# Own instruction orders for the prologue and batch 0 of a transformer block

## The diff under test

The prologue and batch 0 become one sequence with strings of its own on all five engines. Weight steps (I, J, A), the first batch's transposes (X) and the FFN weights' preparation (I) are ordinary steps among the others; the counters for banks and halves run on from them, in place of a second bookkeeping for the prologue. Later batches keep their strings. SyncE loads x pair 1 before Wk. In a string a prime means one batch earlier than the step's usual one; L, K, H, B, X, G, W and D usually belong to the next batch, R on VectorE is the residual after O. On PE: I0 to I2 are dummy products (22, 11 and 21 in place of 22, 13 and 14), J the transposes of a weight, I4 the FFN weights' column means. On ACT: J0 copies Wq's transpose, I0 is the choice of the FFN matrix, I1 and I2 prepare Wo, I3 to I5 the FFN weights, J1 loads the table of exp, H normalises x, W writes the turned x to DRAM and D reads it back, X makes its high half, P that of the probabilities. On DVE: L and K are x's statistics, M the masked maximum, Q turns the probabilities, B turns x.

```diff
+    PE_FIRST = """I0 J0 I1 J1 J2 A0 X0' X1' I2 G0' G1' X2' A1 S0 S1 X3' S2 S3 G2' G3' I4 V0 S4 S5 S6 V1 S7 O0 V2 O1 V3 O2
+        O3 Y0 G0 G1 O4 O5"""
+    ACT_FIRST = """J0 I0 H0' H1' A0 X0' X1' I1 H2' I2 G0' G1' X2' H3' A1 J1 X3' E0 E1 I3 E2 I4 E3 G2' G3' H0 H1 H2 H3 E4 W0
+        E5 P0 I5 P1 V0 V1 E6 D0 O0 P2 P3 E7 V2 O1 V3 O2 X0 X1 O3 X2 P4 Y0 P5 G0 X3 O4"""
+    DVE_FIRST = """L0' K0' I0 L1' K1' J1 J2 L2' I1 K2' A0 X0' X1' I2 L3' K3' J3 G0' G1' X2' L0 M0 L1 M1 L2 A1 X3' M2 Q0 I3
+        K0 K1 M3 Q1 L3 Q2 K2 Q3 G2' G3' I4 K3 B0 B1 M4 B2 B3 M5 Q4 Q5 M6 V0 I5 V1 M7 R0 Q6 V2 Q7 R1 V3
+        X0 X1 R2 R3 G0 Y0 X2 X3 G1 R4"""
+    POOL_FIRST = """L0' L1' L2' L3' L0 L1 L2 L3 P0 P1 C0 P2 P3 C1 C2 C3 P4 P5 C4"""
+    SP_FIRST = """I0 A0' A1' A2' A3' P0 P1 Q0 Q1 P2 Q2 P3 A0 Q3 A1 A2"""
     PE_ORDER = """S0 S1 Y1' G2' S2 G3' S3 O6' O7' S4 S5 F0' V0 Y2' F1' Y3' S6 O0 V1 V2 S7 O1 F2' V3 F3' Y0 O2 O3 O4 G0 G1
         O5"""
...
-    PE_BEFORE = "D22 W0 W1 D13 A0 X0 X1 D14 W2 G0 G1 X2 X3 A1 G2 G3"
-    ACT_BEFORE = "B0 W0 H0 H1 A0 X0 X1 J0 H2 H3 G0 J1 G1 X2 X3 A1 G2 G3 E0 U0"
-    DVE_BEFORE = "B0 L0 L1 W1 B1 L2 L3 A0 X0 X1 W2 J0 G0 G1 X2 X3 A1 G2 G3"
+    WARM = (22, 11, 21)
...
             load_x(Batch(0, 0), 0)
-            sp.dma_start(wk[:, :, :], Wk.rearrange("(k p) n -> p k n", p=PART)).then_inc(wk_loaded, 16)
             load_x(Batch(0, 0), 1)
+            weight(wk, Wk, wk_loaded)
...
-            sequence(0, PE_ORDER)
+            sequence(0, PE_FIRST)
             for s in range(1, B - 1):
                 sequence(s, PE_ORDER)
```

More of the change, by code:

```diff
@@ L90, in sandwich_block_kernel @@
     SP_LAST = """P2 Z0' Q2 Z1' Z2' Z3' Z0 Z1 Z2 Z3 Z4"""
-    PE_BEFORE = "D22 W0 W1 D13 A0 X0 X1 D14 W2 G0 G1 X2 X3 A1 G2 G3"
-    ACT_BEFORE = "B0 W0 H0 H1 A0 X0 X1 J0 H2 H3 G0 J1 G1 X2 X3 A1 G2 G3 E0 U0"
-    DVE_BEFORE = "B0 L0 L1 W1 B1 L2 L3 A0 X0 X1 W2 J0 G0 G1 X2 X3 A1 G2 G3"
+    WARM = (22, 11, 21)
     AHEAD = {"W": 1, "R": 1, "A": 2}
-    def steps_of(text):
-        return [(w[0], int(w[1:])) for w in text.split()]
     def turns_of(text, ahead="LKHBXGWD"):
@@ L138, in other, with exists @@
             return Batch(self.known, by)
-        def exists(self, first=0):
-            return first <= self.known < B
+        def exists(self):
+            return 0 <= self.known < B
     def jobs_of(turns):
@@ L148, in jobs_of, with turns_at @@
                     yield (kind, n, g, ahead)
-            elif kind in "VOYFG":
+            elif kind in "VOYFGXA":
                 yield (kind, n, 0, ahead)
[L152 to L163, removed]
+    def turns_at(s, first, order, last):
+        return turns_of(first if s == 0 else order if s < B - 1 else last)
     numbers = {}
     for s in range(B):
-        for kind, n, g, ahead in jobs_of(PE_TURNS if s < B - 1 else PE_LAST_TURNS):
-            if begins(kind, n) <= s + ahead < B:
-                numbers[(kind, n, g, s + ahead)] = len(BEFORE_JOBS) + len(numbers)
+        for kind, n, g, ahead in jobs_of(turns_at(s, PE_FIRST, PE_ORDER, PE_LAST)):
+            if 0 <= s + ahead < B:
+                numbers[(kind, n, g, s + ahead)] = len(numbers)
     class Job:
@@ L175, in __init__, with split_count, places_of @@
             self.bank, self.used = place % NB, place // NB
[L177 to L183, removed]
+    SPLITS = [(kind, n) for kind, n, ahead in turns_of(ACT_FIRST) if kind in "XA" and ahead == 0]
+    def split_count(kind, n):
+        return SPLITS.index((kind, n)) + 1
+    def places_of(first, order, last):
         at = {}
         for s in range(B):
-            for kind, n, ahead in turns_of(order if s < B - 1 else last):
+            for kind, n, ahead in turns_at(s, first, order, last):
                 at[(kind, n, s + ahead)] = len(at)
         return at
-    in_pe, in_act = places_of(PE_ORDER, PE_LAST), places_of(ACT_ORDER, ACT_LAST)
-    in_dve, in_pool = places_of(DVE_ORDER, DVE_LAST), places_of(POOL_ORDER, POOL_LAST)
+    in_pe, in_act = places_of(PE_FIRST, PE_ORDER, PE_LAST), places_of(ACT_FIRST, ACT_ORDER, ACT_LAST)
+    in_dve, in_pool = places_of(DVE_FIRST, DVE_ORDER, DVE_LAST), places_of(POOL_FIRST, POOL_ORDER, POOL_LAST)
     def follows(places, then, first):
@@ L205, in sandwich_block_kernel @@
     turned_by_pe = counts_of(in_act, "T")
[L207 to L213, removed]
     def t_count(b, n, g):
@@ L446, in _, with load_ffn @@
             load_x(Batch(0, 0), 0)
-            sp.dma_start(wk[:, :, :], Wk.rearrange("(k p) n -> p k n", p=PART)).then_inc(wk_loaded, 16)
             load_x(Batch(0, 0), 1)
-            sp.dma_start(wv[:, :, :], Wv.rearrange("(k p) n -> p k n", p=PART)).then_inc(wv_loaded, 16)
-            sp.dma_start(wo_raw[:, :, :], Wo.rearrange("(k p) n -> p k n", p=PART)).then_inc(wo_loaded, 16)
+            weight(wk, Wk, wk_loaded)
+            weight(wv, Wv, wv_loaded)
+            weight(wo_raw, Wo, wo_loaded)
             load_x(Batch(0, 0), 2)
             load_x(Batch(0, 0), 3)
[L454 to L462, removed]
+            def load_ffn():
+                sp.wait_ge(chosen_ready, 1)
+                op = sp.value_load(chosen[0:1, 0:1], min_val=0, max_val=NOPS - 1)
+                sp.dma_start(wf_raw[:, :, :], ffn_W[bass.ds(op, 1), :, :].rearrange("o (k p) n -> p (o k) n", p=PART)
+                             ).then_inc(wf_loaded, 16)
+                sp.dma_start(bias_raw[:, :], ffn_b[bass.ds(op, 1), :].broadcast_to([PART, D])).then_inc(wf_loaded, 16)
             def turned_pairs(b, n):
@@ L476, in sequence @@
                     b = Batch(s, ahead)
-                    if not b.exists(2 if kind == "A" else 0):
+                    if not b.exists():
                         continue
-                    if kind == "A":
+                    if kind == "I":
+                        load_ffn()
+                    elif kind == "A" and b.known == 1:
+                        sp.wait_ge(x_loaded[n], 16)
+                        load_x(b, n)
+                    elif kind == "A":
                         added = Job(b.other(-2), "O", 2 * n + 1)
@@ L492, in sequence @@
                         store(b, n)
-            sequence(0, SP_ORDER)
+            sequence(0, SP_FIRST)
             for s in range(1, B - 2):
@@ L548, in sequence @@
                     b = Batch(s, ahead)
-                    if not b.exists(kind in "LX"):
+                    if not b.exists():
                         continue
@@ L579, in sequence @@
                                                 ).then_inc(x_lo_ready[c], 1)
-            for p in range(NP):
-                x_scales(Batch(0, 0), p)
-            sequence(0, POOL_ORDER)
+            sequence(0, POOL_FIRST)
             for s in range(1, B - 1):
@@ L624, in x_hi, with g_hi_quarter @@
                          cols(job.bank).rearrange("p (k s) -> p k s", k=KC))
-            def g_hi_quarter(job, n, ready):
+            def g_hi_quarter(job, n):
                 c, m = n // 2, n % 2
@@ L629, in g_hi_quarter @@
                     keep_first(job, g_first[:, m, :], cols(job.bank, PART))
-                round_bank(job, g_hi[:, m, c * BANK:(c + 1) * BANK], cols(job.bank), ready)
+                round_bank(job, g_hi[:, m, c * BANK:(c + 1) * BANK], cols(job.bank), g_hi_ready)
             def normalise_x(b, p):
@@ L659, in choice, with setup @@
                 nc.scalar.activation(neg_gumbel[:, :], log_u[:, :], ACT.Ln, scale=-1.0).then_inc(choice_act, 1)
-            def ffn_weights(step):
+            def setup(step):
                 if step == 0:
+                    choice()
+                elif step == 1:
+                    act.wait_ge(wo_loaded, 16)
+                    row_sums(0, wo_raw[:, 0, :])
+                    row_sums(1, wo_raw[:, 1, :]).then_inc(row_sums_ready, 1)
+                elif step == 2:
+                    act.wait_ge(neg_means_ready, 1)
+                    centred(0, wo_raw[:, 0, :], wo[:, 0, :])
+                    centred(1, wo_raw[:, 1, :], wo[:, 1, :]).then_inc(wo_ready, 1)
+                elif step == 3:
                     act.wait_ge(wf_loaded, 32)
@@ L668, in ffn_weights @@
                     row_sums(4, bias_raw[:, :]).then_inc(row_sums_ready, 1)
-                elif step == 1:
+                elif step == 4:
                     act.wait_ge(neg_means_ready, 2)
@@ L674, in ffn_weights @@
                 else:
+                    act.wait_ge(wf_fine, 1)
                     nc.scalar.activation(wf_hi[:, :, :], wf[:, :, :], ACT.Identity).then_inc(wf_hi_ready, 1)
[L677 to L708, removed]
             def slot_read(b, n, kind):
@@ L731, in sequence @@
                     here = slice(t0 % 2, t0 % 2 + t1 - t0)
-                    if kind == "E":
+                    if kind == "I":
+                        setup(n)
+                    elif kind == "J" and n == 0:
+                        act.wait_ge(w_transposed, 1)
+                        nc.scalar.activation(wT[:, 0, :, :].rearrange("p k n -> p (k n)"), score[:, 0, 0, :],
```

(172 more changed lines are left out.)

## The computation

```python
def reference(x, Wq, Wk, Wv, Wo, W, b, logits, u):        # x: 8 x 1024 x 256, float32
    def attn(x):
        q, k, v = x @ Wq, x @ Wk, x @ Wv
        scores = causal(einsum('bsd,btd->bst', q, k))      # -max above the diagonal
        p = softmax(scores * 256 ** -0.5, axis=-1)
        return einsum('bst,btv->bsv', p, v) @ Wo
    def ffn(x):
        idx = argmax(log_softmax(logits) - log(-log(u)))   # one of 8 weight matrices
        return x @ W[idx] + b[idx]
    x = x + layernorm(attn(layernorm(x)))
    return x + layernorm(ffn(layernorm(x)))
```

## The kernel as it stood

| | |
|---|---|
| time, median of 3 runs (lowest to highest) | 393.39 us (392.33 to 393.52) |
| the profiled execution: time, span | 393.5 us, 391.7 us |
| TensorE (PE) busy | 374.6 us, 96% |
| VectorE (DVE), ScalarE (ACT), GpSimd (POOL) busy | 310.7, 286.6, 224.2 us |
| mean granted TensorE clock | 0.993 |
| chain that ended last | PE 80%, issue 6%, DMA 5% |

### Its profile

How to read it: one execution, slowest core, us unless ns; L and a number is a source line. 1 busy time by engine, 2 the same in 40 slices (tenths; PEclk the granted TensorE clock), 3 DMA queues, 4 the chain that set the end, 5 groups by cost and what they waited for, 6 DMA issues and landing times.

```text
span 391.7 us, 7843 instructions
## 1 busy us (share of the span) xinstructions
PE 374.6 (96%) x2634; PEld 352.7 (90%) x2634; DVE 310.7 (79%) x714; ACT 286.6 (73%) x768; POOL 224.2 (57%) x398
## 2 busy tenths in 40 slices
PE   7879889999999999999999999999999999999993
PEld 6768779999999998999999998999999998999993
DVE  4688756898988988799887989799887979457566
ACT  5995658677778688686878687786878777665753
POOL 5223457555774568646774658737675647503825
PEclk9999989999999999999999999999999999999998
DMA  6405993279835989269854889269864788006012
GB/s 214 149 23 189 244 255 92 89 225 248 241 135 152 254 236 243 87 219 224 219 176 141 262 234 230 101 217 228 223 196 141 244 221 210 1 2 202 24 59 80
DMA packets 44892, 67.89 MB, mean 173 GB/s; under 512 B 7604, under 2 KB 37556, under 8 KB 43956
## 3 DMA queue, kind: packets, MB, share of 16 engines
q1 hardware_dynamic: 39536, 52.44, 45.6%
q10 hardware_dynamic: 5316, 14.94, 15.9%
HBM read 34.41 MB, written 32.96 MB: 172 GB/s over the span
## 4 chain that ended last, share of the span: by engine, by line
PE 80%; issue 6%; DMA 5%; POOL 2%; POOLq 2%; ACT 2%; DVE 1%; ACTq 1%; DVEq 0%
PE bank L1056 55%; PE score L1056 21%; DMA x_turn<-x_kept 3%; PE bank L1199 3%; POOLq L542 1%; DMA x_kept<-x_turn 1%; PE score L1153 1%; PE bank L1170 1%; DVE xT_lo L994 1%; ACTq L789 1%; ACT f_junk L814 1%; POOLq L540 0%; POOL x_shift L543 0%; POOL f_rstd L525 0%; POOL x_nm L539 0%
## 5 line engine op out<-in xcount | busy, mean ns | idle before, releaser
L571 POOL TENSOR_TENSOR pT_lo<-p_turn,pT_hi 128x640 fp32r<-128x640 f32 (+7 forms) x58 | 83.0, 1441 | 10.1 <-ACT pT_hi L752 10.0
L1056 PE MATMUL bank<-v_hi,pT_lo 128*128 128x258 f32 x288 | 82.9, 288 | 0.9 <-DVE v_lo L836 0.7
L1056 PE MATMUL bank<-v_lo,pT_hi 128*128 128x258 f32 x288 | 81.1, 282 | 0.0
L1056 PE MATMUL bank<-v_hi,pT_hi 128*128 128x258 f32 x288 | 81.1, 281 | 0.0
L525 POOL TENSOR_TENSOR o_rstd<-o_ss,minus_half 128x1 f32<-128x1 f32 x64 | 40.4, 634 | 66.7 <-ACT o_junk L797 66.6
L1056 PE MATMUL score<-xT_hi,g_lo 128*128 128x384 f32 (+4 forms) x176 | 62.4, 355 | 2.4 <-DVE g_lo L836 2.4
L1056 PE MATMUL score<-xT_hi,g_hi 128*128 128x384 f32 (+4 forms) x176 | 61.0, 347 | 0.0
L1056 PE MATMUL score<-xT_lo,g_hi 128*128 128x384 f32 (+4 forms) x176 | 60.9, 346 | 0.0
L1056 PEld LDWEIGHTS bank<-v_hi,pT_lo 128*128 128x128 f32 x288 | 54.3, 189 | 4.2 <-issue 3.5
L963 DVE CUSTOM_DVE_ANT_0 neg_scores<-score,mask 128x128 f32<-128x128 f32 (+3 forms) x64 | 48.0, 750 | 12.0 <-PE score L1056 10.6
L745 ACT ACTIVATE probs<-neg_scores,neg_max 128x128 f32<-128x128 f32 (+3 forms) x64 | 49.3, 770 | 8.1 <-DVE neg_max L963 7.8
(11 more groups left out here) (117 smaller groups left out, 1051.8 us busy)
## 6 DMA issues: line engine op xcount, KB each, us to landing
x_sb<-in_L_attn_x_dram SPq DMA_DIRECT2D x32, 256.0 KB, 4.9
out_dram<-f_sb SPq DMA_DIRECT2D x31, 256.0 KB, 3.5
x_kept<-x_turn ACTq DMA_DIRECT2D x7, 1024.0 KB, 5.3
x_turn<-x_kept ACTq DMA_DIRECT2D x28, 256.0 KB, 5.9
p_kept<-p_turn SPq DMA_DIRECT2D x7, 960.0 KB, 5.0
p_turn<-p_kept SPq DMA_DIRECT2D x28, 240.0 KB, 4.3
p_kept<-p_turn SPq DMA_DIRECT2D x8, 704.0 KB, 3.1
p_turn<-p_kept SPq DMA_DIRECT2D x32, 176.0 KB, 5.9
```

What stands on the lines that cost most here:

```text
L571: nc.gpsimd.tensor_tensor(p_half(pT_lo, b, n), p_quads(n), p_half(pT_hi, b, n).bitcast(f32), ALU.subtract).then_inc(p_lo_ready, 1)
L1056: last = nc.tensor.matmul(dst, l, r, start=(i == 0), stop=(i == len(passes) - 1))
```

## A guess before measuring

The prediction took TensorE to set the time from batch 1 on; waits 6.8, slow clock 1.6 and prologue 0.4 us sum to 8.8 us at most, 7 expected, giving 386.4 us, range 383.8 to 390.5.

## On the chip

The edit saved 1.4% of the run time.

The kernel after the change took 387.0 us (median of 4 runs, 386.71 to 387.87), the kernel before beside it 392.86 us (391.74 to 393.52): ratio 0.9857, 95% interval 0.9827 to 0.9888, 5.9 us less.

A forecast was written before the change was run, and what follows sets the result against it.

The forecast's parts named there:

- a sum of 8.8 us: Most the change could win: 6.8 us of TensorE waits, 1.6 us of slow clock, 0.4 us in the prologue.
- Time won before batch 1 reaches the end: TensorE is busy throughout 90 to 140 us, so time won or lost before batch 1 should reach the end nearly whole.
- Three of the four gaps in batch 0: TensorE's waits after the first scores for g_lo (2.4 us), y (1.8 us) and v_lo (0.7 us) would go.
- x's way to the next batch: Batch 1's x, written to DRAM and read back, should land some 6 to 7 us earlier, about when G0 needs it.
- The fourth gap and the slow stretch behind it: TensorE's 1.9 us wait for the reloaded xT_lo would go, and 1.6 us lost at clock 0.68 come back.
- The reload and the loads of the probabilities share the DMA queues: Reason given for expecting 7 us of the at most 8.8 us: x's read-back and the probabilities' loads share queues.
- The prologue, 0.4 us, half of a wait of 0.8 us: Loading x pair 1 and copying Wq's transpose early may win half of a 0.8 us wait; an estimate.
- The way to the slower side: Earlier x traffic delays the probabilities; O0 to O5 stall by more than is won, 396 us; slower given chance 0.07.

## Looking back

### Why the prediction was right, and where it was not

The kernel went from 392.86 to 387.0 us because TensorE's idle time before the first scores of batch 1 fell from 10.4 to 4.8 us; 4.9 of these 5.6 us are three waits in batch 0 that are gone. Those scores start at 55.00 us in place of 61.16, and the span shrank by 6.4 us. The forecast was 386.4 us. That it came so near is partly luck: of a sum of 8.8 us, 3.5 us did not come, and 1.8 us had been taken off for a reason that was not the one. The range's lower end, 383.8 us, lay below the 384.6 that the sum at its most would give.

- **Time won before batch 1 reaches the end: right.** TensorE is busy 49.73 of the 50 us from 90 to 140 after the change, 50.00 before; 6.2 us at the first scores of batch 1 became 6.4 us of span.
- **Three of the four gaps in batch 0 would close, 4.9 us: right.** The waits for g_lo (2.4 us), y (1.8) and v_lo (0.7) are gone. The value product V0 now runs while g_lo is made, and O2 and O3 while y is made. With these two moves put back, on all engines that take part, the kernel took 389.12 us, 2.1 us more than the 387.02 us of the new order on the same chip. They give less than the 4.2 us of their two gaps, because with VectorE's new order g_lo is ready sooner anyway (1.2 us came back), and because the wait for x is 0.5 us shorter when TensorE comes later. These make 2.5 us; the rest of the difference to 2.1 was not traced.
- **x's way to the next batch had to come earlier, by 6 to 7 us: right, and more, 8.0 us.** x of batch 1 is written 7.3 us earlier (38.87 to 31.62 us) and lands at 44.17 in place of 52.16 us. It is a condition of the gain and not a part of it that could be added: with the write and the read-back put back late, and all else new, the kernel took 398.85 us, 4.8 us slower than the kernel before beside it, and TensorE waited 12.1 us for x.
- **The fourth gap and the slow stretch behind it would go, 1.9 and 1.6 us: wrong; this is the step that failed.** I let x land "about when G0 would now need it" and counted the wait as gone. It landed at 44.17 us, and TensorE had done its work at 44.7 us; but G0 needs x's low half, and from landing to there ScalarE and VectorE take 2.4 us (copies of 0.51 and 0.53 us and a subtraction of 1.31 us on the chain). So G0 waits 1.89 us as before: TensorE and x both came forward by about 8 us, and their distance stayed. With the read-back left out for batch 1 the kernel took 384.83 us, the wait was 0.9 us, the slow stretch was gone, and the span was 2.4 us shorter than after the change: most of the missing 3.5 us lies there.
- **"The reload and the loads of the probabilities share the DMA queues" as the reason for 7 in place of 8.8: not what happened.** The reload took 6.29 us, 6.66 before. The profile lists the two on queues of their own (q10 for x, q1 for the probabilities); what they share is the 16 DMA engines, of whose time q10 took 58% and q1 42% from 36 to 45 us. If that sharing cost anything, it shows elsewhere: the third pair of probabilities came back no earlier (ScalarE takes it at 47.33 us, before at 47.39), its reads taking 6.2 us from issue to landing in place of 5.5. That cost nothing here, because in the new order O4 and its high half stand behind G0 and x's halves. In the kernel before with x early and nothing else changed, they stood ahead: G0 moved by only 0.3 us, the probabilities' read-back of 7.81 us had become its condition, on ScalarE and on TensorE alike, and 391.99 us came out, 2.1 us gained.
- **The prologue, 0.4 us, half of a wait of 0.8 us: not shown.** That wait, for x's low half ahead of G0 of batch 0, is as long after the change (0.80 us) as before (0.77). G0 of batch 0 starts 0.6 us earlier in the profiled runs (13.49 to 12.87), but in the traces of five other kernels with the new prologue's order on TensorE, ScalarE and VectorE it starts anywhere from 12.85 to 13.64 us, and in a second trace with the old prologue at 13.40. The early load of x pair 1 is not needed: with Wk loaded first again the time was 387.02 us and that G0 started at 12.85 us.
- **The way to the slower side** (early x traffic delays the probabilities, O0 to O5 stall): the probabilities were held up, but TensorE stalled for it only where they stood ahead of G0: 2.0 us before O1 and O4 in the kernel before with x early, none in the kernel after.

So neither half does it alone: x early without the new order won 2.1 us, in the one form that was run, the new order without x early lost 4.8 us, both together won 5.9. How the gain beyond the two moves divides among v_lo, the prologue and VectorE's and ScalarE's other moves was not measured apart.

### What to carry to other kernels

When the engine that sets the time and a transfer meet at one step, bring both forward and follow the transfer to the operand that the step reads, not to its landing: the steps behind the landing (2.4 us here) decide whether a gap is left. Before an order is undone or taken over in part, look at what stands ahead of that step on every engine that works in order; a step behind a late one waits with it, even if its own data are there. A gain that needs two moves can't be read from either alone.

### What the runs showed that I had not expected

The slow stretch behind a gap is no fixed cost of the gap. After the change G0's wait of 1.89 us was followed, from the fifth pass on, by eight passes 0.42 to 0.43 us apart, the lower of TensorE's two clock levels (1.2 GHz), which cost 1.6 us; with only Wk's load put back ahead of x pair 1 a wait of 1.76 us was followed by passes 0.23 us apart, at the full 2.4 GHz. A longer wait alone does not bring it either: in the kernel before, the wait of 2.37 us for g_lo was followed by full clock (1.00 in the 5 us behind it). The Trainium skill's page "TensorE: Matmul & The Clock Gate" (section "Wait — 56ns, not 53.3ns?") gives 426.7 and 215.7 ns between passes of 512 columns at the two levels; the traces agree on the first (0.42 to 0.43 us), and show 0.23 us for the second. The same page (section "What's actually happening") says that the point at which the clock changes varies from run to run of one kernel as it starts. Here the mean granted clock of a whole run varies within one kernel, from 0.991 to 0.998 over four runs after the change. With one trace of each kernel it is not shown that the stretch behind G0 is what varies from run to run; nor do the times follow the clock run by run (387.12 us at 0.991, 386.89 at 0.998).

The read-back of x took 6.3 us in the new order and 8.0 us with the late one, for the same megabyte. I did not find out why.
